# Moving each block's output scaling two key tiles later on VectorE, behind five pulled-forward chunks, in a fused attention kernel on eight cores

## The chip, the cores and the metric

One Trainium2 chip; the same program runs on all eight of its cores, each on its own sequence of 4096 rows (the batch of 8). The time is the device time in microseconds (us) of the slowest core, lower is better. No data passes between the cores.

## The reference

What one core computes, with x of 4096 x 1024, 16 heads of 64 in the first attention, and 8 experts of width 128 in the second part:

```python
xn = layernorm(x)
Q, K, V = xn @ Wq, xn @ Wk, xn @ Wv                    # 16 heads of 64
alpha = softmax(Q K^T / 8)                             # over ALL 4096 keys
alpha = where(causal, alpha, 0)                        # masked AFTER the softmax
s = alpha @ V
# g: router over 8 experts, q, k, v as sums over the active experts,
#    one causal attention head of width 128, output through the experts, then silu
out = x + s * g
```

The mask comes after the softmax, so the denominator of a row needs the exponentials above the diagonal too, while the numerator needs only those on and below it.

## The kernel before

Four stages, each ended by a barrier of all engines: P0 (layernorm, transposes, router), P1 (expert projections, the width-128 attention, its output through silu), P3 (the 16-head attention), CMB (x + s * g). Both hunks of the diff are in P3, about two thirds of the time.

P3 loops over 8 pairs of heads (`NPAIR`). For one pair the work is a list of items, `P3_PAIRS[p]`, built on the host by `p3_sched` and `build_p3_items`; every engine walks the same list in the same order, each with its own share, and they are tied by semaphores that count items.

- **C2 (j, t)**: query block j (512 queries, j from 7 down to 0) against key tile t (128 keys, t from 0 to 4j+3). TensorE makes scores for both heads (L851) in a buffer of two PSUM banks; ScalarE takes the exponential of all 1024 columns into `expCs` (L1289); TensorE multiplies it with V and adds up in `PB[2]` (L836; on the diagonal L821 and L827, where GpSimd first makes the masked copy at L511). A 65th column of ones gives the sum of the exponentials of the lower triangle. This multiplication (`pv_outer`) is issued two C2 items late: after the scores of C2 number m comes the one of number m-2 (list `pend`).
- **C1 (i, c)**: the chunk c of at most 512 keys above the diagonal for query tile i, needed for the denominator alone. TensorE scores (L865), ScalarE exponential into one of three scratch tiles (L1304, narrow chunks L1307), VectorE sum along the row into `tmpc` (L1167). ScalarE waits before chunk m until VectorE has reduced chunk m-3 (`vC1r`). With the last chunk of a query tile (`lastf`) VectorE adds the partial sums in a tree of single-column additions (L1188) and copies the result into `Dup` (L1196).
- **QKVa / QKVb**: 16 per pair but the last, the projections of Q, K and V for the next pair (L765 and L768; L780, a copy by VectorE, transposes at L788, four copies).

Scores of C2, C1 and QKV items rotate through three PSUM buffers (`pool_wait`), so TensorE can be at most three items ahead of ScalarE. There are 144 C2 and 136 C1 items in a pair; `p3_sched` spreads the C1 items evenly (`target`), nearly always one after each C2, and makes sure that before C2 (j, 4j+3) all chunks that block j needs are in the list (`need`).

The **output scaling** of block j on VectorE: wait until the last `pv_outer` of the block has added its eight counts (`tU2`), add the upper and lower sums (L1207), reciprocal (L1213), eight multiplications from `PB[2]` to `s_stage` (L1217), then `vC2` is raised by a drain (L1222). In VectorE's order it stands at item C2 (j, 4j+3). Three users wait for `vC2` of block j: TensorE, before `pv_outer` of (j-1, 0), which overwrites `PB[2]`; it comes after the scores of C2 (j-1, 2); GpSimd, before it issues the store `s_sp<-s_stage` (L519), at its item C2 (j, 4j+3), with the masks of the next block behind it; and through that store the later scaling of block j-2.

In short, around the end of a block the items are, with F for C2 (j, 4j+3), c for a C1 item and numbers for t of block j-1: `F c 0 c 1 c 2 c 3`. `pv_outer` of F is issued after the scores of 1.

Of the kernel before, what the change touches and what calls it, by code (L numbers as in the profile page):

```python
# [10 lines left out]
ALU = mybir.AluOpType  # L11
# [42 lines left out]
C1_NIT = len(C1_ITEMS)  # L54


def p3_sched():
    import math
    c2l = [(j, t) for j in range(7, -1, -1) for t in range(4 * j + 4)]
    need = {j: len([it for it in C1_ITEMS if it[0] >= 4 * j]) for j in range(8)}  # L60
    sched = []
    c1p = 0
    for k, (j, t) in enumerate(c2l):
        if t == 4 * j + 3:
            while c1p < need[j]:
                sched.append(("C1", C1_ITEMS[c1p]))
                c1p += 1
        sched.append(("C2", (j, t)))
        target = min(C1_NIT, math.ceil((k + 1) * C1_NIT / len(c2l)))
        while c1p < target:  # L70
            sched.append(("C1", C1_ITEMS[c1p]))
            c1p += 1
    assert c1p == C1_NIT
    return sched


SCHED = p3_sched()
C2_NIT = 144

# [123 lines left out]
class Builder:  # L203
# [899 lines left out]
    def vector_p3(self, e):  # L1103
        s, sem = self, self.sem
        PB, PBb = s.PB, s.PBb
        QTb = [s.QT, s.R3[:, 0:4096]]
        KTb = [s.KT, s.R3[:, 4096:8192]]
        Vaub = [s.Vau, s.R3[:, 8192:12352]]
        POOLV = [PB[0], PB[1], PB[3]]
        POOLVB = [PBb[4], PBb[5], PBb[7]]  # L1110
        for c in range(12):
            e.wait_ge(sem["dWgt0" if c % 2 == 0 else "dWgt1"], 16 * (c // 2 + 1))
            w = c // 4
            cc = c % 4
            src_ = s.stage[:, (c % 2) * 2048:(c % 2) * 2048 + 2048]
            dst = s.R2[:, w * 8192 + cc * 2048: w * 8192 + (cc + 1) * 2048]
            if w == 0:
                e.tensor_scalar(dst, src_, QSCALE, None, ALU.mult).then_inc(sem["vWc"], 1)
            else:
                e.tensor_copy(dst, src_).then_inc(sem["vWc"], 1)  # L1120
        for par in range(2):
            vv = Vaub[par].rearrange("p (nt w) -> p nt w", w=130)
            e.memset(vv[:, :, 64:65], 1.0)
            e.memset(vv[:, :, 129:130], 1.0)

        def emit_qkva(it):
            pp, n = it["pp"], it["n"]
            e.wait_ge(sem["tQ3"], it["tQ3"])
            e.tensor_copy(QTb[pp % 2][:, n * 512:(n + 1) * 512],
                          POOLV[it["slot"]][:, 0:512])  # L1130
            e.tensor_copy(KTb[pp % 2][:, n * 512:(n + 1) * 512],
                          POOLV[it["slot"]][:, 512:1024]).then_inc(sem["vQ3"], 1)

        def emit_qkvb(it):
            pp, n = it["pp"], it["n"]
            e.wait_ge(sem["tQ3"], it["tQ3"])
            e.tensor_copy(s.vtt[:], POOLV[it["slot"]][:, 0:512]).then_inc(sem["vQ3"], 1)
            e.wait_ge(sem["tV3"], it["tV3"])
            last = None
            for b in range(4):  # L1140
                nt = 4 * n + b
                last = e.tensor_copy(
                    Vaub[pp % 2][:, nt * 130:nt * 130 + 130]
                    .rearrange("p (a y) -> p a y", a=2)[:, :, 0:64],
                    POOLVB[it["slot"]][:, b * 128:(b + 1) * 128]
                    .rearrange("p (a y) -> p a y", a=2))
            last.then_inc(sem["vV3"], 1)

        for it in P3_PRE:
            (emit_qkva if it["kind"] == "QKVa" else emit_qkvb)(it)  # L1150

        for p in range(NPAIR):
            e.memset(s.Dup[:], 0.0)
            e.drain()
            for it in P3_PAIRS[p]:
                k = it["kind"]
                if k == "QKVa":
                    emit_qkva(it)
                    continue
                if k == "QKVb":  # L1160
                    emit_qkvb(it)
                    continue
                if k == "C1":
                    i, c, kw = it["i"], it["c"], it["kw"]
                    m1 = it["aC1"]
                    e.wait_ge(sem["aC1"], m1)
                    e.tensor_reduce(  # L1167
                        s.tmpc[:].rearrange("p (h c) -> p h c", h=2)[:, :, c:c + 1],
                        s.c1scr((m1 - 1) % 3)[:, 0:2 * kw]
                        .rearrange("p (h k) -> p h k", h=2),  # L1170
                        AX.X, ALU.add).then_inc(sem["vC1r"], 1)
                    if not it["lastf"]:
                        continue
                    e.drain()
                    nchunks = c + 1
                    srcs = {hh: [s.tmpc[:, hh * 8 + cc:hh * 8 + cc + 1]
                                 for cc in range(nchunks)] for hh in range(2)}
                    lvl = 0
                    while max(len(srcs[0]), len(srcs[1])) > 1:
                        base = (lvl % 2) * 8  # L1180
                        scr = 0
                        nxt = {0: [], 1: []}
                        for hh in range(2):
                            lst = srcs[hh]
                            for a2 in range(0, len(lst) - 1, 2):
                                dstc = s.tca[:, base + scr:base + scr + 1]
                                scr += 1
                                e.tensor_tensor(dstc, lst[a2], lst[a2 + 1], ALU.add)  # L1188
                                nxt[hh].append(dstc)
                            if len(lst) % 2 == 1:  # L1190
                                nxt[hh].append(lst[-1])
                        e.drain()
                        srcs = nxt
                        lvl += 1
                    for hh in range(2):
                        e.tensor_copy(s.Dup[:, i * 2 + hh:i * 2 + hh + 1], srcs[hh][0])  # L1196
                    e.drain()
                    continue
                j, t = it["j"], it["t"]
                if t != 4 * j + 3:  # L1200
                    continue
                prevspill = p * 4 + (5 - j) // 2 + 1
                if prevspill >= 1:
                    e.wait_ge(sem["dS30" if j % 2 == 0 else "dS31"], 16 * prevspill)
                e.wait_ge(sem["tU2"], p * 64 + (7 - j) * 8 + 8)
                dcols = bass.AP(PB[2], 64, [[1024, 128], [512, 2], [128, 4]])
                e.tensor_tensor(  # L1207
                    s.dtot[:].rearrange("p (q h) -> p h q", h=2),
                    dcols,
                    s.Dup[:, 8 * j:8 * j + 8].rearrange("p (q h) -> p h q", h=2),  # L1210
                    ALU.add)
                e.drain()
                e.reciprocal(s.dinv[:], s.dtot[:])  # L1213
                e.drain()
                for qt in range(4):
                    for h in range(2):
                        e.tensor_scalar(  # L1217
                            s.s_stage[:, (j % 2) * 512 + qt * 128 + h * 64:
                                      (j % 2) * 512 + qt * 128 + h * 64 + 64],
                            PB[2][:, h * 512 + qt * 128: h * 512 + qt * 128 + 64],  # L1220
                            s.dinv[:, qt * 2 + h:qt * 2 + h + 1], None, ALU.mult)
                e.drain().then_inc(sem["vC2"], 8)  # L1222

    def scalar_prog(self, e):
        s, sem = self, self.sem
# [113 lines left out]
```

## Time and profile before

| | us |
|---|---|
| timed runs, median of 3 | 3815.35 |
| timed runs, lowest and highest | 3733.36, 3854.75 |
| the profiled execution | 3738.51 |
| its span on the slowest core (core 5) | 3737.0 |
| spans of all eight cores | 3723.8 to 3737.0 |
| stage P3 on core 5, from the first score exponential to the last block's scaling | about 1154 to 3563 |

Mean granted TensorE clock by core: 0.789 to 0.795 of full speed. How to read it: the busy shares of the whole span are means over four unlike stages. In P3 each engine walks the item list, so the question is which engine's queue never waits. In a timeline the first number is the start in us from the start of the span, the second how long it took, and in brackets stands how long the engine had been idle before it and what ended that. ScalarE starts an exponential before the last one has ended, so the pace is the distance of the starts, not the duration.

### The profile page before, as it was taken

How to read it: one execution, taken by the hardware profiler on the slowest of the kernel's cores; microseconds unless marked ns; L12 is line 12 of the kernel's file. 1: busy time of each engine (PE TensorE's matmuls, PEld its weight loads, DVE VectorE, ACT ScalarE, POOL GpSimd, SP SyncE). 2: the span in 40 equal slices, each digit the busy share in tenths (PEclk: the TensorE clock that was granted, in tenths of full speed). 3: DMA queues.
4: the chain of work that ended last, by engine and by line, in shares of the span. 5: the costliest groups of instructions: out<-in, count | busy, mean ns of one | idle time of the engine just before them, and what ended most of it. 6: DMA issues, size and time to landing. Idle time of an engine off the chain costs nothing.

```text
span 3737.0 us, 60418 instructions; the slowest of 8 cores (3723.8 to 3737.0 us)
## 1 busy us (share of the span) xinstructions
PE 2552.4 (68%) x18642; PEld 1150.5 (31%) x18642; DVE 2320.1 (62%) x6185; ACT 2152.0 (58%) x2500; POOL 254.3 (7%) x706
## 2 busy tenths in 40 slices
PE   0212999775737777877878787777787777778700
PEld 0201444332313333333333333333333333333300
DVE  3426777503325677667667667767766766777733
ACT  3000000162105688779779778878967977999900
POOL 0020000000000001001001000100100100010121
PEclk9996999888978876886786787687678678766655
DMA  6550000001140000000000000000000000000078
GB/s 180 170 145 1 1 1 1 1 1 72 53 146 1 4 4 7 3 4 8 3 3 6 5 4 4 7 3 4 8 3 4 6 5 3 6 7 4 6 245 297
DMA packets 40390, 133.94 MB, mean 36 GB/s; under 512 B 6290, under 2 KB 6290, under 8 KB 40082
## 3 DMA queue, kind: packets, MB, share of 16 engines
q1 hardware_dynamic: 27346, 88.12, 7.3%
q0 software_dynamic: 12736, 41.95, 3.8%
q8 instruction: 163, 2.67, 0.3%
q14 instruction: 145, 1.19, 0.1%
HBM read 96.50 MB, written 33.55 MB: 35 GB/s over the span
## 4 chain that ended last, share of the span: by engine, by line
PE 33%; ACT 21%; DVE 17%; issue 15%; DMA 10%; DVEq 3%; POOL 0%; ACTq 0%; SPq 0%; POOLq 0%
ACT expC L1289 7%; ACT stagef L1304 6%; PE PB L851 6%; PE PB L865 5%; PE PB L836 5%; DMA stagef<-x 5%; DVE cacc L1051 4%; PE PB L765 4%; PE PB L768 3%; PE PB L780 3%; ACT stagef L1289 3%; PE PB L724 3%; ACT R L1304 3%; DMA s_stage<-s_sp 2%; DVE stagef L1051 2%
## 5 line engine op out<-in xcount | busy, mean ns | idle before, releaser
L1167 DVE TENSOR_REDUCE tmpc<-stagef 128x2 f32<-128x1024 bf16 (+2 forms) x726 | 811.2, 1127 | 246.6 <-ACT stagef L1304 185.4
L1289 ACT ACTIVATE expC<-PB 128x1024 bf16<-128x1024 f32 x768 | 863.3, 1124 | 87.1 <-PE PB L851 87.1
L1304 ACT ACTIVATE stagef<-PB 128x1024 bf16<-128x1024 f32 x600 | 675.5, 1126 | 137.2 <-PE PB L865 132.1
L1167 DVE TENSOR_REDUCE tmpc<-R 128x2 f32<-128x1024 bf16 (+2 forms) x362 | 406.2, 1122 | 120.8 <-ACT R L1304 91.7
L1289 ACT ACTIVATE stagef<-PB 128x1024 bf16<-128x1024 f32 x384 | 434.2, 1131 | 72.2 <-PE PB L851 72.2
L652 PE MATMUL PB<-R,xnT 128*128 128x512 bf16 x1536 | 340.4, 381 | 74.5 <-DVE qk_tmp L1051 73.0
L851 PE MATMUL PB<-R 64*128 64x512 bf16 x1152 | 287.9, 488 | 147.2 <-ACT stagef L1304 78.9
L851 PE MATMUL PB<-QTt,KTt 64*128 64x512 bf16 x1152 | 286.5, 485 | 144.3 <-ACT stagef L1304 76.9
L1304 ACT ACTIVATE R<-PB 128x1024 bf16<-128x1024 f32 x296 | 334.3, 1129 | 61.9 <-PE PB L865 58.5
L1269 ACT ACTIVATE expC<-PB 128x512 bf16<-128x512 f32 x144 | 83.7, 597 | 406.0 <-PE PB L692 405.0
L865 PE MATMUL PB<-R 64*128 64x512 bf16 (+3 forms) x1088 | 255.2, 460 | 43.9 <-ACT expC L1289 24.8
L865 PE MATMUL PB<-KTt,QTt 64*128 64x512 bf16 (+3 forms) x1088 | 253.4, 457 | 44.0 <-ACT expC L1289 25.1
L765 PE MATMUL PB<-xnT,R 128*128 128x512 bf16 x512 | 216.9, 424 | 53.7 <-DVE R L1120 51.0
L652 PEld LDWEIGHTS PB<-R,xnT 128*128 128x128 bf16 x1536 | 146.0, 98 | 257.9 <-issue 95.9
L768 PE MATMUL PB<-xnT,R 128*128 128x512 bf16 x512 | 213.5, 417 | 0.0
L836 PE MATMUL PB<-Vau,expC 128*128 128x65 bf16 x2680 | 180.4, 219 | 13.9 <-DVEq L1222 13.9
L836 PE MATMUL PB<-R,expC 128*128 128x65 bf16 x2680 | 179.5, 218 | 15.1 <-DVEq L1222 15.1
L836 PEld LDWEIGHTS PB<-Vau,expC 128*128 128x128 bf16 x2680 | 130.3, 112 | 127.9 <-issue 127.9
L836 PEld LDWEIGHTS PB<-R,expC 128*128 128x128 bf16 x2680 | 129.5, 112 | 128.5 <-issue 128.5
L851 PEld LDWEIGHTS PB<-R 64*128 64x128 bf16 x1152 | 72.5, 97 | 297.8 <-issue 293.2
L851 PEld LDWEIGHTS PB<-QTt,KTt 64*128 64x128 bf16 x1152 | 72.2, 97 | 292.4 <-issue 288.2
L511 POOL TENSOR_SCALAR_AFFINE_SELECT mask<-expC 128x128 bf16<-128x128 bf16 x304 | 81.2, 290 | 1188.8 <-ACT expC L1289 1126.2
(167 smaller groups left out, 3053.0 us busy)
## 6 DMA issues: line engine op xcount, KB each, us to landing
stagef<-x SPq DMA_DIRECT2D x96, 512.0 KB, 4.8
out<-stagef SPq DMA_DIRECT2D x32, 512.0 KB, 4.1
g_sp<-stagef SPq DMA_DIRECT2D x32, 256.0 KB, 2.0
s_sp<-s_stage POOLq DMA_DIRECT2D x64, 128.0 KB, 2.4
expC<-g_sp POOLq DMA_DIRECT2D x32, 256.0 KB, 6.8
R<-qp POOLq DMA_DIRECT2D x8, 512.0 KB, 5.7
R<-kp POOLq DMA_DIRECT2D x8, 512.0 KB, 4.7
R<-vp POOLq DMA_DIRECT2D x8, 512.0 KB, 4.7
```

The costliest lines, as they stand in the source:

```text
L652: last = e.matmul(PB[pb][:, half * 512:(half + 1) * 512], s.xnT[:, ct * 4096 + qt * 128: ct * 4096 + (qt + 1) * 128], src[:, ct * 1024 + h ...
L724: last = e.matmul(pbo[:, half * 512:(half + 1) * 512], aoT[qt % 2][:, ei * 128:(ei + 1) * 128], op_r[:, ei * 1024 + half * 512: ei * 1024 ...
L765: e.matmul(POOL[it["slot"]][:, 0:512], Wq[:, ct * 1024 + pp * 128: ct * 1024 + (pp + 1) * 128], mv, start=(ct == 0), stop=(ct == 7), skip_ ...
L768: last = e.matmul(POOL[it["slot"]][:, 512:1024], Wk[:, ct * 1024 + pp * 128: ct * 1024 + (pp + 1) * 128], mv, start=(ct == 0), stop=(ct == 7),
L780: last = e.matmul(POOL[it["slot"]][:, 0:512], Wv[:, ct * 1024 + pp * 128: ct * 1024 + (pp + 1) * 128], mv, start=(ct == 0), stop=(ct == 7) ...
L836: e.matmul(PB[2][:, h * 512 + qt * 128: h * 512 + qt * 128 + 65], stat, Vau[:, t * 130 + h * 65: t * 130 + h * 65 + 65], start=first, stop ...
L851: last = e.matmul(POOL[it["slot"]][:, h * 512:h * 512 + 512], stat, mv, start=True, stop=True, tile_position=(64 * h, 0))
L865: last = e.matmul(POOL[it["slot"]][:, h * 512:h * 512 + kw], statq, mvk, start=True, stop=True, tile_position=(64 * h, 0))
L1051: e.scalar_tensor_tensor(out, PB[pb][:, ei * 128:(ei + 1) * 128], mask[:, qt * 8 + ei:qt * 8 + ei + 1], acc[:], ALU.mult, ALU.add).then_in ...
L1167: e.tensor_reduce(s.tmpc[:].rearrange("p (h c) -> p h c", h=2)[:, :, c:c + 1], s.c1scr((m1 - 1) % 3)[:, 0:2 * kw] .rearrange("p (h k) -> p ...
L1289: e.activation(s.expCs(es), PB[[0, 1, 3][it["slot"]]][:, :], AF.Exp).then_inc(sem["aC2"], 1)
L1304: e.activation(scr[:, 0:1024], pbsrc[:, 0:1024], AF.Exp).then_inc(sem["aC1"], 1)
```

## The change

Two edits in P3. In `p3_sched`, after the last C2 item of each block the target is raised so that at least five C1 items follow at once (as far as any are left). And VectorE's output scaling of block j is no longer at item C2 (j, 4j+3) but at C2 (j-1, 1); that of block 0 comes after the whole list of the pair. TensorE, ScalarE and GpSimd are unchanged apart from the order of the items.

```diff
         sched.append(("C2", (j, t)))
         target = min(C1_NIT, math.ceil((k + 1) * C1_NIT / len(c2l)))
+        if t == 4 * j + 3:
+            target = min(C1_NIT, max(target, c1p + 5))
         while c1p < target:
             sched.append(("C1", C1_ITEMS[c1p]))
             c1p += 1
...
         for p in range(NPAIR):
+            emit_evac = self.emit_evac_fn(e, p)
             e.memset(s.Dup[:], 0.0)
             e.drain()
             for it in P3_PAIRS[p]:
...
                 j, t = it["j"], it["t"]
-                if t != 4 * j + 3:
-                    continue
-                prevspill = p * 4 + (5 - j) // 2 + 1
-                ... (wait, L1207, L1213, L1217, vC2: the body moved unchanged)
+                if t == 1 and j <= 6:
+                    emit_evac(j + 1)
+            emit_evac(0)
+
+    def emit_evac_fn(self, e, p):
+        s, sem = self, self.sem
+        PB = s.PB
+
+        def emit_evac(j):
+            prevspill = p * 4 + (5 - j) // 2 + 1
+            if prevspill >= 1:
+                e.wait_ge(sem["dS30" if j % 2 == 0 else "dS31"], 16 * prevspill)
+            e.wait_ge(sem["tU2"], p * 64 + (7 - j) * 8 + 8)
+            dcols = bass.AP(PB[2], 64, [[1024, 128], [512, 2], [128, 4]])
+            e.tensor_tensor(
+                s.dtot[:].rearrange("p (q h) -> p h q", h=2),
+                dcols,
+                s.Dup[:, 8 * j:8 * j + 8].rearrange("p (q h) -> p h q", h=2),
+                ALU.add)
+            e.drain()
+            e.reciprocal(s.dinv[:], s.dtot[:])
+            e.drain()
+            for qt in range(4):
+                for h in range(2):
+                    e.tensor_scalar(
+                        s.s_stage[:, (j % 2) * 512 + qt * 128 + h * 64:
+                                  (j % 2) * 512 + qt * 128 + h * 64 + 64],
+                        PB[2][:, h * 512 + qt * 128: h * 512 + qt * 128 + 64],
+                        s.dinv[:, qt * 2 + h:qt * 2 + h + 1], None, ALU.mult)
+            e.drain().then_inc(sem["vC2"], 8)
+        return emit_evac
```

Written out for one pair, the items behind the last C2 of each block, C for a chunk that closes a query tile:

```
block ended   before                     after
7             F c 0 C 1 c 2 c 3 ...      F c C c c c 0 1 2 3 4 5
6             F c 0 c 1 c 2 C 3 ...      F c c c C c 0 1 2 3 4 c 5
5             F c 0 c 1 c 2 c 3 ...      F c c c c C 0 1 2 3 4 c 5
4             F c 0 c 1 c 2 c 3 ...      F c c c c c 0 1 2 3 4 5 c
3             F c 0 c 1 c 2 c 3 ...      F c c c c c 0 1 2 3 4 c 5
2             F c 0 c 1 c 2 C 3 ...      F c c c C c 0 1 2 3 4 c 5
1             F c 0 c 1 c 2 C F          F c c c C 0 1 2 F
0             F                          F
```

The count of C1, C2 and QKV items is the same; the QKV items keep their places by number in the list: in both lists one QKVb stands right before C of (6, 5), one behind the chunk that follows (5, 5), and one near the start of block 3 (before: behind 3; after: behind 2).

## Rows read from the trace of the kernel before

**Rows 1.** The page, parts 1 and 2: busy time, TensorE clock in 40 slices

```profile
PE 2552.4 (68%) x18642; PEld 1150.5 (31%) x18642; DVE 2320.1 (62%) x6185; ACT 2152.0 (58%) x2500; POOL 254.3 (7%) x706
...
PEclk9996999888978876886786787687678678766655
```

**Rows 2.** Waits of ScalarE in P3: who waited, for whom, total, times, longest

```profile
ACT stagef L1304 <- PE PB L865: 132.1, 28, 8.4
...
ACT stagef L1304 <- DVE tmpc L1167: 5.1, 17, 0.5
```

**Rows 3.** Waits of VectorE in P3 that end at the scaling

```profile
DVE dtot L1207 <- PE PB L827: 57.2, 53, 1.8
```

**Rows 4.** Timeline of ScalarE, steady work before block 4 ends (start, duration)

```profile
1376.06 1.11 ACT L1304 ACTIVATE stagef<-PB 128x1024 bf16<-128x1024 f32 x1
1376.96 1.12 ACT L1289 ACTIVATE expC<-PB 128x1024 bf16<-128x1024 f32 x1
```

**Rows 5.** Timeline of VectorE, the reduction of the chunk in rows 4

```profile
1377.26 1.22 DVE L1167 TENSOR_REDUCE tmpc<-stagef 128x2 f32<-128x1024 bf16 x1 [0.61 <-ACT stagef L1304]
```

**Rows 6.** Timeline of all engines around the scaling of block 4

```profile
1383.77 1.22 ACT L1289 ACTIVATE expC<-PB 128x1024 bf16<-128x1024 f32 x1
...
1386.38 0.21 DVE L1196 COPY Dup<-tca 128x1 f32<-128x1 f32 x2
...
1387.02 0.17 DVE L1207 TENSOR_TENSOR dtot<-PB,Dup 128x8 f32<-128x8 f32 x1 [0.42 <-PE PB L827]
...
1387.54 1.62 DVE L1217 TENSOR_SCALAR s_stage<-PB,dinv 128x64 bf16<-128x64 f32 x8
...
1389.35 0.60 PE L836 MATMUL PB<-Vau,stagef 128*128 128x65 bf16 x8 [0.86 <-DVEq L1222]
...
1389.88 0.61 PE L865 MATMUL PB<-KTt,QTt 64*128 64x512 bf16 x2
1390.28 0.63 PE L851 MATMUL PB<-QTt,KTt 64*128 64x512 bf16 x2
...
1390.73 1.02 ACT L1304 ACTIVATE R<-PB 128x1024 bf16<-128x1024 f32 x1 [0.24 <-DVE tmpc L1167]
...
1391.40 0.61 PE L851 MATMUL PB<-QTt,KTt 64*128 64x512 bf16 x2
```

**Rows 7.** Timelines of VectorE: reductions back to back; trees of eight and four sums

```profile
1350.31 1.22 DVE L1167 TENSOR_REDUCE tmpc<-stagef 128x2 f32<-128x1024 bf16 x1 [0.19 <-issue]
1351.44 1.21 DVE L1167 TENSOR_REDUCE tmpc<-R 128x2 f32<-128x1024 bf16 x1
...
1442.85 0.65 DVE L1188 TENSOR_TENSOR tca<-tmpc 128x1 f32<-128x1 f32 x8
...
1444.88 1.22 DVE L1167 TENSOR_REDUCE tmpc<-R 128x2 f32<-128x1024 bf16 x1
...
3362.45 0.37 DVE L1188 TENSOR_TENSOR tca<-tmpc 128x1 f32<-128x1 f32 x4
...
3363.55 2.35 DVE L1167 TENSOR_REDUCE tmpc<-stagef 128x2 f32<-128x1024 bf16 x2
```

**Rows 8.** Timeline of all engines around the scaling of block 1

```profile
1451.47 1.63 DVE L1217 TENSOR_SCALAR s_stage<-PB,dinv 128x64 bf16<-128x64 f32 x8
...
1453.66 0.77 POOL L519 DMA_DIRECT2D s_sp<-s_stage  x1 [4.03 <-DVEq L1222]
...
1455.13 0.21 PE L821 MATMUL PB<-Vau,mask 128*128 128x64 bf16 x1 [2.71 <-POOL mask L511]
...
1455.71 0.50 PE L865 MATMUL PB<-KTt,QTt 64*128 64x384 bf16 x2
...
1456.32 0.81 ACT L1307 ACTIVATE stagef<-PB 128x768 bf16<-128x768 f32 x1 [1.91 <-PE PB L865]
```

**Rows 9.** The chain of waits: QKVb matmuls, start, length, at the two clocks

```profile
1320.72 1.74 PE PB L780 x8
...
1352.42 3.37 PE PB L780 x8
```

More of the change, by code:

```diff
@@ L1199, in vector_p3 @@
                 j, t = it["j"], it["t"]
-                if t != 4 * j + 3:
-                    continue
-                prevspill = p * 4 + (5 - j) // 2 + 1
[L1203 to L1221, printed above, removed]
@@ L1222, in vector_p3 @@
-                e.drain().then_inc(sem["vC2"], 8)
+                if t == 1 and j <= 6:
[27 more added lines that the diff above has]
+        return emit_evac
```

## The prediction

> **What bounds the kernel now.** I read the busy shares first and trust them little: no engine is above 68% [rows 1]. The edits touch only P3, so I asked there who waits for whom. ScalarE is the engine whose queue runs through: in steady work it starts a 1024-column exponential every 0.90 us (1376.06, 1376.96) with no idle time shown [rows 4]. Its waits in P3 are for TensorE's scores [rows 2]; the long ones (up to 8.4 us) stand where a QKV item occupies TensorE, and the change removes none of that. For VectorE's reductions it waits almost never: 5.1 us in 17 waits in the largest such group, out of 2400 us of P3 [rows 2]. VectorE itself stands in front of the scaling for 57.2 us in 53 waits [rows 3]. That is the idle time which the move takes away, and it is idle time of an engine that isn't the bound.
>
> Around one scaling [rows 6], counted from F, the start of the block's last C2 exponential (1383.77): the scaling starts at F+3.25 and its last multiplication ends at 1389.16 (F+5.4), 2.14 us after it began. TensorE, stopped before the first product of the next block, goes on 0.19 us later, and 0.53 us behind that it makes the next scores. ScalarE meanwhile has six queued items, c 0 c 1 c 2, and is stopped for 0.24 us. So today the scaling is as good as hidden.
>
> What it costs now, per pair: 0.4 us at block 7 and 0.24 us at three others (counted in the timeline of ScalarE; the row of block 4 is shown [rows 6]), and 1.91 us at block 1, where the masks of block 0 stand on GpSimd behind the store [rows 8]. Together 3.0 us, 24 us over eight pairs. This is the most that a better place could give.
>
> **The change, step by step.** No instruction is added or removed; the work on each engine is the same. What changes is the order on VectorE and the distance between two points.
>
> *The deadline.* TensorE stops at the product of (j-1, 0), issued behind the scores of (j-1, 2). The first exponential that can't start without it was item 7 behind F (F c 0 c 1 c 2, then c). Now it is item 9 (F c c c c c 0 1 2, then 3): 9 x 0.904 = 8.1 us behind F instead of 6.3. The slack grows by 1.8 us.
>
> *The scaling.* Before, at most the chunk in front of F was ahead of it on VectorE. Now all five chunks are, in VectorE's own order, though item (j-1, 1) comes only two items later. A reduction starts 1.20 us after its exponential started (1376.06 to 1377.26) [rows 4, 5], the first of the five thus at F+2.1. Back to back they go 1.13 us apart (1350.31, 1351.44) [rows 7], slower than the 0.90 us at which ScalarE can deliver. Five end at F+2.1+5.65 = F+7.75. The wait on `tU2` is over by then: the last product of the block needs the scores of (j-1, 1), and its buffer comes free with the fourth chunk, near F+5. The scaling starts at F+7.8 instead of F+3.25: 4.5 us later, against 1.8 us of slack. That is the whole argument.
>
> *From there to ScalarE*: 0.06 to begin, 2.14 for the scaling, 0.19 and 0.53 on TensorE [rows 6], and 0.61 from scores to exponential (1455.71 to 1456.32) [rows 8]: 3.5 us. With R for the end of the fifth reduction, ScalarE is stopped for R + 3.5 - 8.1.
>
> *Trees.* When a chunk closes a query tile VectorE adds a tree: 2.03 us for eight sums (1442.85 to 1444.88), 1.10 for four (3362.45 to 3363.55) [rows 7]; I take 1.4 for five and 1.6 for six between them. They used to lie in gaps of 0.61 us per chunk [rows 5]; inside the run of five there is no gap. Per block, with narrower chunks taken off both sides:
>
> - block 7 (tree of four, one chunk of half width): R = 8.4, deadline 7.7, stop 4.2
> - block 6 (five): R = 9.15, stop 4.5
> - block 5 (six, the last chunk): R = 9.3, stop 4.7
> - block 4: its tree stands before F and ends at 1386.6 [rows 6], F+2.85: R = 8.5, stop 3.9
> - block 3: R = 8.15 (a little of an earlier tree is left), stop 3.5
> - block 2 (eight): R = 2.1+3.4+0.6+2.0+1.13 = 9.25, deadline 7.7, stop 5.05
> - block 1 (three chunks, one of 768 columns, tree of eight): R = 8.5. Here masks wait on GpSimd behind the store: from the end of the scaling (1453.10) to the next exponential were 3.22 us [rows 8]. So 8.5+0.06+2.14+3.22 = 13.9 against a deadline of 7.0: stop 6.9
> - block 0: scaled at the end of the list as before. Nothing, and the 2 us that the turn of the pair costs stay
>
> Sum 32.75 us per pair instead of 3.0, about 29.5 more, 236 us over eight pairs. Nothing absorbs it: ScalarE's work is the same and it has no other idle time in these places. VectorE and TensorE are only later themselves.
>
> *C2 without C1.* After the run come three to six C2 with no chunk between. At the lower clock (1.2 GHz) TensorE needs 1.1 us for one (scores, a product with V, next scores: 1390.28 to 1391.40) [rows 6], more than ScalarE's 0.90. About eight such items per pair, 0.2 us each: 1.6 us, 13 in all. At the higher clock it is nothing.
>
> *QKV items close behind.* One QKVb stands six C2 behind block 7's end, one behind block 5's, one behind block 6's. They hid part of their time behind two or three queued exponentials; now the queue has just run dry. It is worth at most 1.8 us each (two items of 0.90); I take 2 us per pair in seven pairs, 14.
>
> The clock can add to that. The granted clock moves between its two levels all through P3 [rows 1], and a QKVb's eight matmuls take 1.74 us at one and 3.37 at the other [rows 9]. TensorE's waits at the scaling grow from 0.86 us [rows 6] to about 4. The Trainium skill (TensorE: Matmul & The Clock Gate, What's actually happening) has it that the half-rate clock is the default and that activity releases it; by that rule these waits would put more of the following QKV work at the low level. The sum above takes nothing for it; it is the second rival.
>
> **Sum.** 236 + 13 + 14 = 263 us. The profiled execution took 3738.5, so about 4000. That execution lies near the lowest of the three timed runs (3733); their median of 3815 is 2% above it, and the same spread (3%) is to be allowed above my number.
>
> **The rivals.**
>
> *The other side: the scaling stays hidden.* If VectorE were through with the five chunks by F+4.7, so that R+3.5 stays under 8.1, the stops vanish and the 24 us are won: 3715. For it speaks that VectorE idles 57 us in front of the scaling now. Against it: the fifth exponential only starts at F+4.5, and its reduction can't start before F+5.7. Chance 3%; a further 3% for something between, within 2% (75 us, 9 us per pair), if ScalarE's stops elsewhere shrank with it.
>
> *The low clock spreads.* If each of the three QKV items after a stop runs at the low level where it ran at the high one, each costs 1.6 us more [rows 9], 5 us per pair; if one QKVa (twice the matmuls, so 3.3 us) joins them, 8. Over seven pairs that is 35 to 56 us: about 4050. Chance 9%.
>
> *VectorE keeps up.* If a run of reductions went at ScalarE's pace and the trees fell into gaps, R would be F+4.5+1.2+1.13 = 6.85, the stop 2.2 in six blocks and about 5 in block 1: 18 less 3 per pair, 120 us: 3860. The 1.13 us between starts in four reductions in a row speaks against it. Chance 7%.
>
> **How the numbers follow.** My forecast holds 78%, with its own range of 3940 to 4060. Shares: low clock 9%, VectorE keeps up 7%, hidden 3%, within 2% 3%. The range of 3920 to 4110 leaves out the last three and has the 3% spread above 4000. About 2% is what a measurement of this kernel can tell from no change; faster than that needs more than the 24 us that are there, so 2%; same 4%; slower 94%. I predict 4000 us.
>
> **What the profile after would show.** In VectorE's timeline five reductions 1.13 us apart (and the tree) directly before L1207, and L1207 no longer waiting for L827. In TensorE's, L836 or L821 behind a wait of about 4 us for VectorE's drain. In ScalarE's waits a new group of 56 stops of 3.5 to 7 us, each before an exponential of L1289 and none before L1304, with block 1's the longest; the QKV stops as before, some a little longer. GpSimd's wait at L519 grows from 4 to 8 us. P0, P1 and CMB don't move. I am wrong if ScalarE's stop at block 3, where no tree stands, is under 2 us: then the reductions don't set the start of the scaling; or if the stops are there and the time isn't, which would mean that the QKV stops gave it back.

## The result, and the profile after

| | before | after |
|---|---|---|
| median of 10 runs, us | 3798.5 | 4073.2 |
| lowest to highest, us | 3732.6 to 3854.8 | 4004.4 to 4111.0 |
| ratio | 1 | 1.0731, interval 1.0702 to 1.0761 |
| span of core 5 in the profiled execution, us | 3737.0 | 4003.9 |

The change made the kernel 7.3% slower; the forecast was 4000 us, slower. In some executions the cores of one die run at a lower clock and take some per cent longer: the ratios compare executions without it, and of a profiled execution I read a core of the other die (in the changed kernel core 5, clock 0.774 and 4003.9 us, beside 0.750 and 4077.4 us on core 1).

ScalarE's waits of core 5 over P3 (who waited, for whom, total us, times, longest), to set against [rows 2]:

```profile
ACT expC L1300 <- PE PB L853: 250.4, 53, 10.0
ACT stagef L1300 <- PE PB L853: 181.2, 38, 8.8
ACT stagef L1315 <- PE PB L867: 118.0, 25, 8.6
...
ACT stagef L1315 <- DVE tmpc L1170: 4.2, 13, 0.4
```

The 132.1 us in the largest group of chunk exponentials are now 118.0. What grew is the waiting for scores of C2 items: 250.4 + 181.2 = 431.6 us in 91 waits, where the kernel before had 159 us in 35. That is 56 waits more, one for each scaling but those of block 0; at seven of them, block 5 of the pairs with projections, the stop and the wait for a projection are one.

VectorE's wait at the scaling, the counterpart of [rows 3]:

```profile
DVE dtot L1217 <- PE PB L829: 45.0, 8, 5.6
```

The 53 waits of before, all at blocks 7 to 1, are gone: in front of those 56 scalings VectorE no longer waits for TensorE. The eight that are shown are new. They are those of block 0 at the end of a pair, some 5.6 us each, where the kernel before showed 0.2, because the chunks that used to be reduced there are done earlier. So the move did what it was made for, and the kernel got slower by it.

Here is the end of block 3 in the changed kernel, the timeline of ScalarE, VectorE, TensorE and GpSimd (start, duration, and in brackets the idle time before). Block 3's last C2 exponential, F, starts at 1428.47:

```profile
1428.47 1.25 ACT L1300 ACTIVATE stagef<-PB 128x1024 bf16<-128x1024 f32 x1
...
1430.42 1.22 DVE L1170 TENSOR_REDUCE tmpc<-stagef 128x2 f32<-128x1024 bf16 x1
...
1431.55 1.21 DVE L1170 TENSOR_REDUCE tmpc<-R 128x2 f32<-128x1024 bf16 x1
...
1432.68 2.34 DVE L1170 TENSOR_REDUCE tmpc<-stagef 128x2 f32<-128x1024 bf16 x2
...
1434.75 0.19 PE L829 MATMUL PB<-Vau,stagef 128*128 128x1 bf16 x1
...
1434.93 1.21 DVE L1170 TENSOR_REDUCE tmpc<-R 128x2 f32<-128x1024 bf16 x1
...
1436.06 1.21 DVE L1170 TENSOR_REDUCE tmpc<-stagef 128x2 f32<-128x1024 bf16 x1
...
1437.18 0.15 DVE L1217 TENSOR_TENSOR dtot<-PB,Dup 128x8 f32<-128x8 f32 x1
...
1437.69 1.63 DVE L1227 TENSOR_SCALAR s_stage<-PB,dinv 128x64 bf16<-128x64 f32 x8
1439.50 0.60 PE L838 MATMUL PB<-Vau,expC 128*128 128x65 bf16 x8 [3.68 <-DVEq L1232]
1439.89 0.77 POOL L521 DMA_DIRECT2D s_sp<-s_stage  x1 [9.45 <-DVEq L1232]
...
1440.73 2.12 ACT L1300 ACTIVATE expC<-PB 128x1024 bf16<-128x1024 f32 x2 [2.92 <-PE PB L853]
```

The reduction at 1430.42 is that of the chunk in front of F; from 1431.55 on the five of the run follow 1.12 to 1.13 us apart. The scaling starts at F+8.7. The last product that it needs, that of F itself, started at 1434.75 (F+6.3), more than 2 us earlier. TensorE stands 3.68 us and ScalarE 2.92.

### The profile page after: what moved, and what is told of

Its sections match the earlier page's. It is cut to its first block, busy times and chain, and to the rows that moved or that the text cites. A ratio compares the mean times of both kernels' runs of the same rounds, so it can differ in the third digit from the quotient of the medians.

```text
span 4077.4 us, 60418 instructions; the slowest of 8 cores (3994.6 to 4077.4 us)
## 1 busy us (share of the span) xinstructions
PE 2647.2 (65%) x18642; PEld 1178.6 (29%) x18642; DVE 2320.5 (57%) x6185; ACT 2169.9 (53%) x2500; POOL 253.8 (6%) x706
## 4 chain that ended last, share of the span: by engine, by line
PE 39%; ACT 20%; issue 13%; DVE 13%; DMA 9%; DVEq 6%; POOL 1%; ACTq 0%; SPq 0%; POOLq 0%
PE PB L654 10%; ACT expC L1300 6%; ACT stagef L1315 6%; PE PB L853 5%; PE PB L838 5%; DMA stagef<-x 5%; DVE tmpc L1170 4%; PE PB L767 3%; PE PB L867 3%; PE PB L770 3%; ACT R L1315 3%; PE PB L726 3%; PE PB L782 3%; ACT stagef L1300 3%; DMA s_stage<-s_sp 2%
## 5 line engine op out<-in xcount | busy, mean ns | idle before, releaser
L1300 ACT ACTIVATE expC<-PB 128x1024 bf16<-128x1024 f32 x768 | 834.1, 1097 | 255.6 <-PE PB L853 251.3
L1315 ACT ACTIVATE stagef<-PB 128x1024 bf16<-128x1024 f32 x600 | 657.7, 1111 | 128.5 <-PE PB L867 119.7
L1300 ACT ACTIVATE stagef<-PB 128x1024 bf16<-128x1024 f32 x384 | 423.0, 1101 | 182.1 <-PE PB L853 182.1
L654 PE MATMUL PB<-R,xnT 128*128 128x512 bf16 x1536 | 410.2, 438 | 70.4 <-DVE qk_tmp L1053 69.5
L867 PE MATMUL PB<-KTt,QTt 64*128 64x512 bf16 (+3 forms) x1088 | 243.1, 439 | 82.4 <-ACT expC L1300 29.7
L767 PE MATMUL PB<-xnT,R 128*128 128x512 bf16 x512 | 224.5, 439 | 54.3 <-DVE R L1122 50.5
L654 PEld LDWEIGHTS PB<-R,xnT 128*128 128x128 bf16 x1536 | 166.3, 109 | 299.4 <-issue 297.0
L770 PE MATMUL PB<-xnT,R 128*128 128x512 bf16 x512 | 222.3, 434 | 0.0
L782 PE MATMUL PB<-xnT,R 128*128 128x512 bf16 x512 | 166.0, 483 | 0.4
```

The lines of the kernel that those rows point to most:

```text
L654: last = e.matmul(PB[pb][:, half * 512:(half + 1) * 512], s.xnT[:, ct * 4096 + qt * 128: ct * 4096 + (qt + 1) * 128], src[:, ct * 1024 + h ...
L767: e.matmul(POOL[it["slot"]][:, 0:512], Wq[:, ct * 1024 + pp * 128: ct * 1024 + (pp + 1) * 128], mv, start=(ct == 0), stop=(ct == 7), skip_ ...
L770: last = e.matmul(POOL[it["slot"]][:, 512:1024], Wk[:, ct * 1024 + pp * 128: ct * 1024 + (pp + 1) * 128], mv, start=(ct == 0), stop=(ct == 7),
L782: last = e.matmul(POOL[it["slot"]][:, 0:512], Wv[:, ct * 1024 + pp * 128: ct * 1024 + (pp + 1) * 128], mv, start=(ct == 0), stop=(ct == 7) ...
L867: last = e.matmul(POOL[it["slot"]][:, h * 512:h * 512 + kw], statq, mvk, start=True, stop=True, tile_position=(64 * h, 0))
L1300: e.activation(s.expCs(es), PB[[0, 1, 3][it["slot"]]][:, :], AF.Exp).then_inc(sem["aC2"], 1)
```

## The experiments

The first four kernels test the terms of the forecast, the fifth is the counterpart of the change, and the last two ask what else is worth doing. A good measure is the time from the scaling of block 7 of one pair to that of the next (the distance of L1207 to itself, the median of the first six such distances), which leaves the other stages out. It is read on core 5, for e4 on core 6 and for e5 on core 2.

| kernel | ratio | pair, us | scaling of block 3 starts at |
|---|---|---|---|
| before | 1 | 307.3 | F+3.3 |
| changed | 1.0731 | 341.2 | F+8.7 |
| e1 move alone | 1.0283 | 321.0 | F+5.4 |
| e2 behind the third chunk | 1.0237 | 319.2 | F+6.6 |
| e3 half reductions | 1.0456 | 327.5 | F+6.9 |
| e4 three chunks, old place | about 1.01 | 311.0 | F+4.3 |
| e5 chunks behind (j-1, 1) | 0.9930 | 303.6 | F+3.2 |
| e6 split projections | 0.9868 | 299 | F+2.8 |
| e7 e5 and split projections | 0.9745 | 292 | F+2.7 |

The stops quoted below are ScalarE's shown idle time. When VectorE is behind, ScalarE is also held back inside the run, so a second number helps: the start of the first exponential behind the stop, from F, less the pace of 0.904 us for each item. At block 3 of pair 0 that is 4.1 us in the changed kernel, 2.6 in e1, 2.0 in e2 and 2.3 in e3.

The schedule edit alone, five chunks and the scaling in its old place, wasn't tried: VectorE would wait for a product that needs a PSUM buffer which needs the fourth chunk's exponential, and that one waits for a reduction behind the waiting scaling. So the engines would wait for each other for good; this is worked out from the list and was not run.

**e1: the move alone.** The two added lines of `p3_sched` are taken out again, and the scaling stays at (j-1, 1).

```diff
-        if t == 4 * j + 3:
-            target = min(C1_NIT, max(target, c1p + 5))
```

> The scaling is moved to C2 (j-1, 1) in VectorE's order, the item list is that of the kernel before. Theory (the chunks that stand ahead of the scaling in VectorE's own order set its start): two chunks are ahead of it. The second one's exponential starts at F+2.7, its reduction ends near F+5.05, the scaling starts there instead of at F+3.25, while the deadline stays at item 7 (F+6.3): ScalarE's stop is 5.05+3.5-6.3, 2.3 us in the blocks without a tree, 3.4 at block 7, about 4.2 at block 1; some 19 us per pair instead of 3, so 130 us more than before: ratio 1.035, about 3865. Rival (the new list costs the time: C2 items without chunks, QKV items behind a run): the list is the old one, so ratio 1.00.

Measured: 1.0283 (1.0214 to 1.0352, expected 1.035), pairs of 321 us, 13.7 more than before (16 expected). The move alone costs this, with the old list. The timeline of VectorE, TensorE and ScalarE at the end of block 3 (F at 1415.46):

```profile
1415.46 1.33 ACT L1298 ACTIVATE stagef<-PB 128x1024 bf16<-128x1024 f32 x1
...
1420.88 0.16 DVE L1215 TENSOR_TENSOR dtot<-PB,Dup 128x8 f32<-128x8 f32 x1
...
1423.19 0.60 PE L836 MATMUL PB<-Vau,expC 128*128 128x65 bf16 x8 [2.89 <-DVEq L1230]
...
1424.42 1.02 ACT L1313 ACTIVATE R<-PB 128x1024 bf16<-128x1024 f32 x1 [2.14 <-PE PB L865]
```

The scaling at F+5.4 (5.05 expected), the stop 2.14 us (2.3 expected). The rival, that the new list is what costs, is out for this part; the interval excludes 1.00.

**e2: the changed list, the scaling behind the third chunk of the run.**

```diff
+            owed = None
+            seen = 0
             for it in P3_PAIRS[p]:
                 k = it["kind"]
+                if owed is not None and seen == 3:
+                    emit_evac(owed)
+                    owed = None
...
                 if k == "C1":
+                    seen += 1
...
-                if t == 1 and j <= 6:
-                    emit_evac(j + 1)
+                if t == 4 * j + 3:
+                    owed, seen = j, 0
```

> The item list is that of the changed kernel, but VectorE does the scaling behind the third chunk of the run instead of behind all five. Theory (VectorE's order): the wait for the last product now decides, near F+5.95, a little behind the third reduction (F+5.5). Stop 5.95+3.5-8.1, 1.3 us in six blocks, about 4.3 at block 1, 12 us per pair instead of 3, and the 27 us for C2 without chunks and QKV behind the run stay: ratio 1.027, about 3835. Rival (the new list): nothing of it is changed, so the time of the changed kernel, ratio 1.07.

Measured: 1.0237 (1.0160 to 1.0314, expected 1.027), 319 us a pair. With not one item moved on TensorE, ScalarE or GpSimd, and the scaling two reductions earlier on VectorE, two thirds of the loss go. VectorE and ScalarE at the end of block 3 (F at 1418.53):

```profile
1418.53 1.26 ACT L1306 ACTIVATE stagef<-PB 128x1024 bf16<-128x1024 f32 x1
...
1425.13 0.17 DVE L1223 TENSOR_TENSOR dtot<-PB,Dup 128x8 f32<-128x8 f32 x1
...
1428.69 2.12 ACT L1306 ACTIVATE expC<-PB 128x1024 bf16<-128x1024 f32 x2 [0.81 <-PE PB L853]
```

The stop is 0.81 us instead of 2.92; counted from F the delay is 2.0 us instead of 4.1. The scaling starts at F+6.6, later than the 5.95 expected. This is the cleanest test of the argument: the place in VectorE's own order carries the larger part.

**e3: the reductions of the run cover half of each chunk.** This leaves half of those chunks' exponentials out of the denominators; all else is the changed kernel.

```diff
+            run = False
...
+                if k == "C2":
+                    run = it["t"] == 4 * it["j"] + 3
...
+                    kr = kw // 2 if run else kw
...
-                        .rearrange("p (h k) -> p h k", h=2),
+                        .rearrange("p (h k) -> p h k", h=2)[:, :, 0:kr],
```

> The changed kernel, but the reductions of the chunks behind each block's last C2 sum only the first half of each chunk's keys, so half of those exponentials are missing from the denominators; ScalarE and TensorE do all their work. Theory (the pace of VectorE's reductions, 1.13 us against ScalarE's 0.90, and the trees lie on the path): VectorE follows ScalarE, R is F+4.5+1.2+0.6 = F+6.3 without a tree. Stops 1.7 us in blocks 3 and 4, 2 to 3.3 in blocks 7, 6, 5 and 2, 4.6 at block 1: 18 to 19 us per pair instead of 31: ratio 1.04, about 3885 to 3890. Rival (the new list, or the distance in items alone): ratio stays 1.07.

Measured: 1.0456 (1.0360 to 1.0552, expected 1.04), 327.5 us a pair, the core's span 3883.6. Two of the four runs took 3895 us and two 3940 and 3947, hence the wide interval; the pairs are read in one of the two shorter ones. VectorE's and ScalarE's rows at the end of block 3 (F at 1415.55):

```profile
1420.92 0.69 DVE L1174 TENSOR_REDUCE tmpc<-R 128x2 f32<-128x512 bf16 x1 [0.23 <-ACT R L1319]
...
1422.44 0.16 DVE L1221 TENSOR_TENSOR dtot<-PB,Dup 128x8 f32<-128x8 f32 x1
...
1425.99 2.12 ACT L1304 ACTIVATE expC<-PB 128x1024 bf16<-128x1024 f32 x2 [1.50 <-PE PB L853]
```

Now VectorE waits for ScalarE inside the run (0.23 us), and the stop is 1.50 instead of 2.92, 1.7 expected. So the pace of the reductions lies on the path. A part would stay with any VectorE, since five exponentials come first: the fifth starts at F+4.5, its reduction 1.2 us later and the next scores' exponential 3.5 us behind the scaling, so at best F+9.2 against F+8.1, by this estimate.

**e4: three chunks behind F, the scaling in its old place.**

```diff
+        if t == 4 * j + 3:
+            target = min(C1_NIT, max(target, c1p + 3))
```

> The scaling stays where the kernel before has it (ahead of all the chunks in VectorE's order), but three chunks are put behind each block's last C2. Theory: nothing is ahead of the scaling on VectorE; the last product needs the scores of (j-1, 1), which need the second chunk's buffer, one ScalarE slot later than before: scaling at F+4.15, next exponential at F+7.65 against F+6.3: stop 1.3 us in six blocks, 3.2 at block 1, 11 us per pair instead of 3: ratio 1.017 to 1.02, about 3800. Rival (only the position in VectorE's order costs time, the run of chunks costs nothing): ratio 1.00. Second rival (the new list costs most of it): ratio 1.04 or more.

Measured: the timed runs spread too far for a ratio (3777 to 3834, median 3821, beside 3740 for before); the fastest is 1% above before. On core 6 of the profiled execution the span is 3752.4 (3723.8 before) and a pair takes 311 us, 3.7 more than before; I had expected 8. The scaling starts at F+4.3, as expected (4.15). Where ScalarE stops behind it, the wait that ended last is one for a reduction:

```profile
ACT stagef L1306 <- DVE tmpc L1169: 28.8, 28, 1.4
...
ACT R L1306 <- DVE tmpc L1169: 15.3, 14, 1.8
```

These are ScalarE's waits for VectorE's reductions, 53.4 us in all its groups instead of 10: the three chunks sit in the scratch tiles behind the waiting scaling, and the fourth has no tile. But TensorE's scores for that fourth chunk were hardly earlier, since TensorE stood in front of (j-1, 0) until the scaling was done. The end of block 3 (F at 1395.52), read on core 6:

```profile
1402.12 0.60 PE L838 MATMUL PB<-Vau,expC 128*128 128x65 bf16 x8 [1.44 <-DVEq L1224]
1402.13 1.22 DVE L1169 TENSOR_REDUCE tmpc<-R 128x2 f32<-128x1024 bf16 x1 [0.18 <-issue]
1402.65 0.61 PE L867 MATMUL PB<-KTt,QTt 64*128 64x512 bf16 x2
1403.50 1.02 ACT L1306 ACTIVATE R<-PB 128x1024 bf16<-128x1024 f32 x1 [0.83 <-DVE tmpc L1169]
```

Both waits end near 1403.3, and both hang on the scaling, so these runs don't tell them apart. The stops behind the scaling sum to 9 to 10 us per pair (11 expected, 3 before), yet a pair grew by less than 4; where the difference went was not traced. In sign the result is as expected: a run of chunks directly behind F costs something even when nothing stands ahead of the scaling. VectorE stands waiting for the last product there (1.04 us at block 3), which is issued later.

**e5: the chunks held back until behind (j-1, 1).** The old place of the scaling, and the list F 0 1 c c c 2.

```diff
         target = min(C1_NIT, math.ceil((k + 1) * C1_NIT / len(c2l)))
+        if t == 4 * j + 3 or (t == 0 and j < 7):
+            continue
+        if (j, t) == (0, 1):
+            target = C1_NIT
```

> The kernel before with the scaling in its old place; the chunks that stood behind C2 (j, 4j+3) and (j-1, 0) are held back until behind (j-1, 1), so the list is F 0 1 c c c 2. Theory: the last product no longer waits for a chunk's buffer; only the mask of F holds it, so the scaling starts near F+2.2 with the deadline unchanged at F+6.3. ScalarE's stops at the scaling (3.0 us per pair) go except 1 us at block 1: 16 us less, ratio 0.995. Rival: the three chunks in a row let VectorE fall behind later and ScalarE waits for a reduction instead: ratio 1.00 to 1.01.

Measured: 0.9930 (0.9909 to 0.9952), 3.7 us less per pair, 26 us in all; 16 were expected. It is more than the 24 us that the forecast put as the most a better place could give; the section on the prediction comes back to it. It is the counterpart of the change: chunks in a row as well (three of them), but behind the point where the block's last product is issued and ahead of the point where the next one needs the scaling. ScalarE and VectorE at the end of block 3 (F at 1398.97):

```profile
1402.13 0.16 DVE L1211 TENSOR_TENSOR dtot<-PB,Dup 128x8 f32<-128x8 f32 x1
...
1404.44 0.60 PE L840 MATMUL PB<-Vau,expC 128*128 128x65 bf16 x8 [0.56 <-DVEq L1226]
...
1405.82 1.02 ACT L1308 ACTIVATE R<-PB 128x1024 bf16<-128x1024 f32 x1
```

The scaling starts at F+3.2 (2.2 expected: the tree and the chunk in front of F still stand ahead of it; so it is at block 4, and at the other five it starts at F+2.2 to 2.5), and ScalarE shows no idle time behind it.

**e6 and e7: the projections in pieces.** Since the scalings are worth so little, I also asked what ScalarE's other idle time would give. Each QKVa with its QKVb became four items (Q, K and V with eight matmuls each, then the transposes), one every eight items and none between F and (j-1, 1). So the projections are also in other places than before. The diff is cut to the list of items:

```diff
-            out.append({"kind": "QKVa", "pp": pp, "n": n})
-            out.append({"kind": "QKVb", "pp": pp, "n": n})
+            for kk in ("Qq", "Qk", "Qv", "Qt"):
+                out.append({"kind": kk, "pp": pp, "n": n})
...
```

> The kernel before with each QKVa and QKVb made into four items (Q, K, V of 8 matmuls each, transposes), one every eight items, none between F and (j-1, 1). Theory: what is left of ScalarE's idle time, about 50 us per pair, comes from TensorE being away for one long item of 16 or 24 matmuls with at most two exponentials queued; pieces of 1.7 to 3.4 us with queued work between are mostly hidden. I expect the QKV stops to halve, 25 us in each of seven pairs: ratio 0.95, about 3560. Rival (TensorE's total work is the bound where QKV items are): ratio 0.99 to 1.00, ScalarE idle in more and shorter pieces.

> Both edits of the two kernels before it in this list. Theory: they act in different places and add up: ratio 0.945, some 16 us below the split alone. Rival: the three chunks in a row and the split items meet: no better than the split alone.

Measured: e6 0.9868 (0.9842 to 0.9894, expected 0.95), e7 0.9745 (0.9719 to 0.9770, expected 0.945), median 3645.6. Both are faster than the kernel before, and the second edit adds at least its own share, but the split gave only about a quarter of the 25 us per pair that I expected. ScalarE's waits in e7 (core 7, the slowest, where a pair takes 296 us), the largest groups:

```profile
ACT expC L1273 <- PE PB L843: 80.4, 82, 2.5
ACT stagef L1273 <- PE PB L843: 70.0, 61, 3.2
ACT stagef L1288 <- PE PB L857: 69.0, 61, 3.2
```

No wait is above 3.5 us any more, where the kernel before has 35 above 5 us, and many of 0.6 to 3 us have come: the idle time went into pieces, as the rival had it, and only a part of it vanished (ScalarE's waits over P3 are 292 us in all, 414 before). The mean granted clock rose too, from 0.79 to 0.82 in e6 and 0.83 in e7; what part of the gain is the clock's these runs don't show. Why no more, I can name but haven't tested: a projection keeps one of the three PSUM buffers until VectorE has copied it out, behind the reductions in its order.

## Why the prediction was right

Point by point, by its own steps.

*The bound.* Right. ScalarE's idle time in front of its C1 and C2 exponentials went from 414 to 651 us (the sums of its groups over P3), 237 more; its work is the same. The stop at block 3, whose smallness would have refuted the argument below 2 us, is 2.92.

*Scaling later than its deadline moves.* Right, shown by e1, e2 and e3 in its three parts: the place, the number of reductions ahead, and their pace. Block 3 was put at F+8.15 and came at F+8.7. The half microsecond that is missing is the chunk in front of F: its reduction is at 1430.42 in the changed kernel because a tree of seven stood ahead of it, and I had counted "a little" for it. The last product came at F+6.3 and not near F+5, since ScalarE is held back inside the run; it was still too early to matter.

*The stops.* The last pair has no projections and shows them clean. ScalarE's waits of that pair (3594 to 3818 us) in the changed kernel:

```profile
ACT expC L1300 <- PE PB L853: 16.8, 4, 5.0
ACT stagef L1300 <- PE PB L853: 13.4, 3, 6.6
ACT stagef L1315 <- DVE tmpc L1170: 0.7, 2, 0.4
```

| block | 7 | 6 | 5 | 4 | 3 | 2 | 1 | sum |
|---|---|---|---|---|---|---|---|---|
| expected | 4.2 | 4.5 | 4.7 | 3.9 | 3.5 | 5.05 | 6.9 | 32.75 |
| shown idle | 3.88 | 4.52 | 5.01 | 2.92 | 2.92 | 4.40 | 6.63 | 30.3 |
| delay from F | 4.35 | 5.12 | 5.86 | 4.17 | 3.88 | 5.13 | 6.88 | 35.4 |

Block 1 (masks behind the store, a tree of eight) is the longest and blocks 3 and 4 are the shortest, as forecast; block 2, forecast second, came behind 5 and 6 in shown idle time. There blocks 4, 3 and 2 are 0.6 to 1 us short, for a reason that the prediction had in its hands: when VectorE is behind, ScalarE is already held back inside the run by the three scratch tiles. In block 3 above, its starts within the run are 1431.79, 1432.91 and 1434.04, 1.12 apart instead of 0.90. Part of the loss is no stop any more.

The forecast's own term, though, was a distance from F (R + 3.5 less the items at ScalarE's pace), and the last row of the table measures that: 35.4 us, 2.6 more than forecast, block 5 alone 1.2. By the same count the kernel before lost 6.3 us in this pair, where I had 3.0 of shown idle time. The two errors cancel: 29.1 us more, and 29.5 were forecast. So the size of this term is in part luck. It also makes the ceiling too low: what a better place could give was put at 24 us, and by starts it was 40 to 50, of which e5 got 26.

*C2 without C1.* Right in kind. Behind the restart of the last pair's block 4 TensorE's score matmuls follow each other like this, at the lower clock (granted 0.50, 1.2 GHz):

```profile
3736.43 0.60 PE L853 MATMUL PB<-R 64*128 64x512 bf16 x2
3736.97 0.62 PE L838 MATMUL PB<-R,expC 128*128 128x65 bf16 x8
3737.52 0.61 PE L853 MATMUL PB<-R 64*128 64x512 bf16 x2
```

That is 1.09 us for one item. From the distances of ScalarE's starts in that pair I count 13 delays of 0.19 us behind a restart, some 2.5 us; I had 1.6 us per pair for them. Those within the runs are in the last row of the table above.

*Projections behind a run.* Right in size, in part by luck: 2 us per pair expected. From the scaling of block 0 of one pair to that of the next, the pairs with projections grew from 307.3 to 341 us, and the last one, which has none, from 252.8 to 283.8. So 31.0 us are stops and small delays (31.1 expected) and the 2.5 to 2.7 left over go with the projections. ScalarE's stops at projections in pair 1, added up from its timeline, are 53.5 us before and 55.9 after, of which I count 4.7 for the one that runs together with block 5's stop:

```profile
1710.79 2.12 ACT L1300 ACTIVATE expC<-PB 128x1024 bf16<-128x1024 f32 x2 [9.67 <-PE PB L853]
```

These 9.67 us less the 5.01 of block 5's stop in the last pair are those 4.7; before it was 3.79. (This QKVb stands behind (4, 2), among block 4's items.) On the mean of the seven pairs the three places behind a run changed by +0.8 (block 7's end), -0.45 (block 6's) and +0.8 (block 5's), 1.1 us together. Another 0.9 us comes at a place that the forecast didn't name, the QKVa and QKVb between the ends of blocks 7 and 6. ScalarE's wait behind them in pair 1, before and changed:

```profile
1563.73 1.02 ACT L1304 ACTIVATE stagef<-PB 128x1024 bf16<-128x1024 f32 x1 [5.79 <-PE PB L865]
...
1598.76 1.02 ACT L1315 ACTIVATE stagef<-PB 128x1024 bf16<-128x1024 f32 x1 [7.07 <-PE PB L867]
```

TensorE's sixteen matmuls of that QKVa took 3.94 us before, at a mean granted clock of 0.92, and 5.22 now, at 0.69. So about half of the term came in the way that was forecast, and half goes with the clock.

*The clock.* The rival that the low level spreads into the projections came only in small part. The granted clock of the whole fell a little (0.792 to 0.774 on core 5). A QKVb's eight matmuls took 1.74 us away from the runs and 3.4 near block 5's end, as before [rows 9]; behind block 7's end they took 2.56. The chain of waits of the changed kernel, pair 0 (start, length):

```profile
1233.40 2.56 PE PB L782 x8
1253.95 1.74 PE PB L782 x8
...
1327.22 1.74 PE PB L782 x8
1363.87 3.43 PE PB L782 x8
```

Behind the ends of blocks 7 and 6 the kernel before had either level, from pair to pair (1.9 to 3.6 us from the first matmul's start to the last one's end), and the changed one has a time between (2.4 to 3.0) with the same mean. Over all seven pairs the 56 QKVa took 242 us on TensorE instead of 236 and the 56 QKVb 148 instead of 145: 9 us more, where the rival had 35 to 56.

By the Trainium skill (TensorE: Matmul & The Clock Gate, What's actually happening) the half rate is the default and activity releases it. The trace doesn't show the stops as what brings the low level here: before block 3's stop the granted clock was 1.00 until 1422.65 and 0.50 from there on, 13 us before TensorE's wait began and while it was at work, and it was 1.00 again from 1443.13, 3.6 us behind the restart. The scores behind the stop shown above, in the last pair, run at the granted 0.50, 1.2 GHz; at block 4 they did so before the change too [rows 6].

*The sum.* The first scaling of P3 to the last took 2331 us before and 2590 after: 259 us, where the forecast had 263. The mechanism is the one that was forecast. That the total is this close is in part luck: the delays behind the scalings were put too low both before and after, by about as much, and half of the term for the projections came another way.

*GpSimd and the other stages.* Its wait before the store was to grow from 4 to 8 us; it is 9.45 at block 3 and 562.5 us in all instead of 246.5. The whole grew by 267 us and the first to the last scaling by 259. Of the other 8, 3 lie between P3's first exponential and its first scaling, which now comes later; P0 and P1 took 2 less, and behind the last scaling it is 6 more. Of these two I have no account; the forecast had them unmoved.

## What to carry to other kernels

When an engine idles before a step, ask whether it is the bound; if it isn't, moving the step later in its queue wins nothing by itself and can cost all the work that is now ahead of it. A step that others wait for has two points, the earliest moment when its input is ready and the moment when its result is needed, and filler work belongs between the two on the engines that run it, and behind the step, not ahead of it, in the queue of the engine that does it. Here five chunks behind F with the scaling behind them cost 7.3%, and three chunks behind (j-1, 1) with the scaling ahead of them gained 0.7%. And when a forecast counts a delay, the state before must be counted in the same way: shown idle time on one side and distances of starts on the other don't subtract.

## What the runs showed of the hardware that I had not expected

ScalarE's recorded durations drift: in an unbroken row of exponentials those of 1024 columns grow from 1.02 us after a stop by 0.01 us with each, while the starts stay 0.904 us apart, and fall back to 1.02 at the next stop. The start of P3 in the kernel before:

```profile
1152.58 1.02 ACT L1289 ACTIVATE expC<-PB 128x1024 bf16<-128x1024 f32 x1
...
1175.35 1.36 ACT L1289 ACTIVATE stagef<-PB 128x1024 bf16<-128x1024 f32 x1
```

The shown idle time is thus less than the loss against the pace (0.24 shown at 1390.73 [rows 6]; the start before it was at 1389.19, so it came 0.64 late). In sums over many short stops this matters: the last pair's seven stops show 30.3 us and are 31.4 by the starts.
